# Splitting the first context by key groups, with its low part on VectorE and the values' weight split later

**Profile.** How to read it: one execution, slowest core, us unless ns; L and a number is a source line. 1 busy time by engine, 2 the same in 40 slices (tenths; PEclk the granted TensorE clock), 3 DMA queues, 4 the chain that set the end, 5 groups by cost and what they waited for, 6 DMA issues and landing times. The chain is left out here.

```text
span 1579.8 us, 54993 instructions
## 1 busy us (share of the span) xinstructions
PE 1490.8 (94%) x23996; PEld 1116.6 (71%) x23996; DVE 1076.4 (68%) x2186; ACT 989.6 (63%) x1741; POOL 299.5 (19%) x241
## 2 busy tenths in 40 slices
PE   4989999999999999999999999999998659999997
PEld 3557777777777777777777777777766438778776
DVE  5476766666666666667666666666788667777761
ACT  3456676766666666667666666666766355656552
POOL 4441112211111111122211111111210331111100
PEclk9999999999999999999999999999999769999999
DMA  6444444444444444444444444444431200000000
GB/s 209 131 134 119 122 117 124 118 116 111 133 127 109 109 115 118 121 118 122 122 111 129 131 109 109 111 122 117 116 95 28 81 1 8 7 8 8 8 8 14
DMA packets 84254, 150.74 MB, mean 95 GB/s; under 512 B 41744, under 2 KB 50208, under 8 KB 84016
## 3 DMA queue, kind: packets, MB, share of 16 engines
q1 hardware_dynamic: 82896, 146.65, 35.0%
q10 hardware_dynamic: 1120, 0.59, 0.1%
HBM read 64.29 MB, written 4.19 MB: 43 GB/s over the span
## 5 line engine op out<-in xcount | busy, mean ns | idle before, releaser
L763 DVE TENSOR_REDUCE mx<-ring 128x1 f32<-128x512 f32 x768 | 493.1, 685 | 168.6 <-PE ring L918 166.8
L727 ACT ACTIVATE PR<-sc 128x512 f32<-128x512 f32 (+1 forms) x832 | 451.4, 597 | 156.0 <-PE sc L946 147.8
L183 DVE SCALAR_TENSOR_TENSOR Kl<-ring,bk_c,Kh 128x512 f16<-128x512 f32 x240 | 152.2, 635 | 171.2 <-ACT Kh L178 170.9
L946 PEld LDWEIGHTS sc<-QS,KS 128*128 128x128 f16 (+1 forms) x3328 | 216.0, 99 | 73.2 <-ACT PR L727 2.4
L946 PE MATMUL sc<-QS,KS 128*128 128x128 f16 (+1 forms) x3328 | 255.4, 219 | 2.4 <-ACT PR L727 1.5
L918 PE MATMUL ring<-KS,QS 96*128 96x512 f16 x768 | 235.4, 382 | 2.9 <-DVE mx L763 2.8
L962 PE MATMUL out_ps<-PR,V 128*32 128x64 f32 x13312 | 233.2, 221 | 1.1 <-ACT PR L727 1.1
L962 PEld LDWEIGHTS out_ps<-PR,V 128*32 128x32 f32 x13312 | 196.7, 110 | 36.9 <-issue 23.0
L178 ACT ACTIVATE Kh<-ring,bk_c 128x512 f16<-128x512 f32 x240 | 139.7, 595 | 132.6 <-PE ring L156 132.6
L664 POOL TENSOR_TENSOR split<-ctx_w,split 128x1024 f16<-128x1024 f32 (+1 forms) x60 | 102.7, 1712 | 423.0 <-ACT split L690 412.0
L664 POOL TENSOR_TENSOR cTl<-ctx_w,cTh 128x1024 f16<-128x1024 f32 (+1 forms) x60 | 96.3, 1604 | 442.8 <-ACT cTh L690 438.2
(11 more groups left out here) (233 smaller groups left out, 2087.4 us busy)
## 6 DMA issues: line engine op xcount, KB each, us to landing
ctx_w<-in_ctx_T SPq DMA_DIRECT2D x32, 1601.0 KB, 7.2
KS<-Kh SPq DMA_DIRECT2D x512, 100.1 KB, 2.2
KS<-Kl SPq DMA_DIRECT2D x256, 100.1 KB, 2.2
QS<-q_rows SPq DMA_DIRECT2D x192, 16.0 KB, 1.9
xN<-in_x SPq DMA_DIRECT2D x4, 512.0 KB, 10.6
out_dram<-res SPq DMA_DIRECT2D x8, 256.0 KB, 2.1
q_rows<-qh SPq DMA_DIRECT2D x2, 512.0 KB, 2.6
q_rows<-ql SPq DMA_DIRECT2D x2, 512.0 KB, 3.1
```

The source lines that it names most:

```text
L183: return dve.scalar_tensor_tensor(Kl[:, o, w], bank[:, 0:GW[g]], bk_c[:, o:o + 1], Kh[:, o, w], ALU.add, ALU.subtract)
L727: act.activation(PR[p_buf(b, t)][0:m, 512 * (j % 2):512 * (j % 2) + 512], sc[j % SC][0:m, :], ACT.Exp).then_inc(exped, 1)
L763: dve.tensor_reduce(mx[:, p, g:g + 1], bank[:, :], AX.X, ALU.max).then_inc(out_ring["B"], 1)
L946: last = pe.matmul(sc[j % SC][0:r, P * i:P * i + P], KS[b.par][:, p, P * t:P * t + r], QS[b.n % 3][:, p, :], start=True, stop=True)
```

**Starting point.**

| | before |
|---|---|
| time, median of 3 runs | 1579.13 us (1578.75 to 1581.47) |
| profiled execution, its own time | 1581.61 us |
| its span | 1579.8 us |
| PE busy | 1490.8 us (94%) |
| DVE busy | 1076.4 us (68%) |
| ACT busy | 989.6 us (63%) |
| POOL busy | 299.5 us (19%) |
| first key matmul starts at | 17.51 us |
| setup's last key matmuls start at | 67.20 us |

**Task.**

```python
def xattn(Q, K, V, W_Q, b_Q, W_K, b_K, W_V, b_V, W_O, b_O):
    q = split_heads(Q @ W_Q + b_Q)
    k = split_heads(K @ W_K + b_K)
    v = split_heads(V @ W_V + b_V)
    scores = einsum('bhqd,bhkd->bhqk', q, k) * inv_sqrt_dk
    out = einsum('bhqk,bhkd->bhqd', softmax(scores), v)
    return combine_heads(out) @ W_O + b_O

x = x + xattn(layernorm(x), ctx_1024, ctx_1024, W_Q, b_Q, ...)
x = x + attn(layernorm(x), ...)      # time mixing
x = x + ffn(layernorm(x), ...)
```

**Patch.** The first context is loaded in four transfers, one for each key group, each with a semaphore of its own, and ScalarE casts a group when it is there. VectorE instead of GpSimd subtracts to form the low part of that context (the context of batch 1 stays with GpSimd). The keys' weight is issued first, then the keys' bias, then the values' weight; VectorE splits the keys' weight first, then forms the four low parts, and splits the values' weight after its second block of low keys. TensorE's first key matmul waits for the keys' weight alone, its first value matmul for the values' weight. Some semaphores are merged.

```diff
--- before.py
+++ after.py
@@ -325,12 +325,13 @@
         ps_q = [st.enter_context(nc.psum_tensor(f"ps_q{i}", [P, 512], F32)) for i in range(4)]
 
         bqs = sb("bqs", [P, NC], F32)
-        kv_in, ident_here, bias_in, wq_in, row_in = (
-            sem(n) for n in ("kv_in", "ident_here", "bias_in", "wq_in", "row_in"))
+        k_in, v_in, bias_in, wq_in, row_in = (
+            sem(n) for n in ("k_in", "v_in", "bias_in", "wq_in", "row_in"))
+        ctx_part = [sem(f"ctx_part{g}") for g in range(NG - 1)] + [ctx_full[0]]
         x_in = [sem(f"x_in{i}") for i in range(XC)]
         scaled = sem("scaled")
-        consts, split, ident16_set, spread_set = sem("consts"), sem("split"), sem("ident16_set"), sem("spread_set")
-        stat, aggr, eps_in, rstd_in, normed = sem("stat"), sem("aggr"), sem("eps_in"), sem("rstd_in"), sem("normed")
+        consts, split = sem("consts"), sem("split")
+        stat, aggr, rstd_in, normed = sem("stat"), sem("aggr"), sem("rstd_in"), sem("normed")
         turned, copied, q_ps, q_hi, q_lo = sem("turned"), sem("copied"), sem("q_ps"), sem("q_hi"), sem("q_lo")
         in_ring, out_ring, k_high, rows_set = keys.in_ring, keys.out_ring, keys.k_high, keys.rows_set
         k_uses = [(o, g) for o in range(NC) for g in range(NG)]
@@ -343,7 +344,9 @@
         with nc.Block() as block:
             @block.sync
             def _(sp):
-                sp.dma_start(ctxT[0][:, :, :], ctx_of(0)).then_inc(ctx_full[0], 16)
+                for g in range(NG):
+                    w = slice(512 * g, 512 * g + GW[g])
+                    sp.dma_start(ctxT[0][:, :, w], ctx_of(0)[:, :, w]).then_inc(ctx_part[g], 16)
                 for i in range(XC):
                     n = slice(XT * i, XT * i + XT)
                     sp.dma_start(xN[:, n, :], x_tiles[:, n, :]).then_inc(x_in[i], 16)
@@ -382,9 +385,7 @@
                 pool.wait_ge(rows_set, 1)
                 pool.memset(keys.KS[0][96:128, :, :].bitcast(F32), TWO_OF_256).then_inc(keys.k_rows_set[0], 1)
                 pool.wait_ge(keys.k_rows_set[0], 1)
-                split_ctx(0)
-                pool.wait_ge(ctx_split, NG)
-                pool.wait_ge(eps_in, 1)
+                pool.wait_ge(scaled, 1)
 
                 pool.tensor_tensor(rstd[:], veps[:], power[:], ALU.pow).then_inc(rstd_in, 1)
                 pool.wait_ge(rstd_in, 1)
@@ -402,37 +403,47 @@
                         dve.wait_ge(x_in[n // XT], 16)
                     dve.bn_stats(stats[:, n, :], xN[:, n, :]).then_inc(stat, 1)
 
-                dve.wait_ge(kv_in, 32)
-                dve.tensor_copy(wkh[:], wk_s[:]).then_inc(split, 1)
-                dve.tensor_copy(wvh[:], wv_s[:]).then_inc(split, 1)
-                dve.wait_ge(split, 2)
-                dve.tensor_tensor(wkl[:], wk_s[:], wkh[:], ALU.subtract).then_inc(split, 1)
-                dve.tensor_tensor(wvl[:], wv_s[:], wvh[:], ALU.subtract).then_inc(split, 1)
-                dve.wait_ge(bias_in, 48)
+                def low_ctx(g):
+
+                    w = slice(512 * g, 512 * g + GW[g])
+                    dve.wait_ge(ctx_high, g + 1)
+                    dve.tensor_tensor(cTl[0][:, :, w], ctxT[0][:, :, w], cTh[0][:, :, w],
+                                      ALU.subtract).then_inc(ctx_split, 1)
+
+                def halves(n, here, whole, high, low):
+                    dve.wait_ge(here, 16)
+                    dve.tensor_copy(high[:], whole[:]).then_inc(split, 1)
+                    dve.wait_ge(split, 2 * n + 1)
+                    dve.tensor_tensor(low[:], whole[:], high[:], ALU.subtract).then_inc(split, 1)
+
+                halves(0, k_in, wk_s, wkh, wkl)
+                for g in range(NG):
+                    low_ctx(g)
+                dve.wait_ge(bias_in, 64)
                 for i in range(nk):
                     keep_low(i)
+                    if i == 1:
+                        halves(1, v_in, wv_s, wvh, wvl)
                     statistics(2 * i)
                     statistics(2 * i + 1)
                 for n in range(NTT):
                     dve.wait_ge(stat, n + 1)
                     dve.bn_aggr(mv[:, n, :], stats[:, n, :]).then_inc(aggr, 1)
                 dve.wait_ge(aggr, NTT)
-                dve.tensor_scalar(veps[:], mv[:, :, 1], EPS, None, ALU.add).then_inc(eps_in, 1)
+                dve.tensor_scalar(veps[:], mv[:, :, 1], EPS, None, ALU.add).then_inc(scaled, 1)
                 dve.wait_ge(wq_in, 16)
-                dve.wait_ge(ident_here, 16)
                 dve.tensor_scalar(wq_s[:], wq_s[:], float(DK) ** -0.5, None, ALU.mult).then_inc(scaled, 1)
                 dve.tensor_scalar(bqs[:], bq_c[:], float(DK) ** -0.5, None, ALU.mult).then_inc(scaled, 1)
                 dve.wait_ge(rstd_in, 1)
                 for n in range(NTT):
                     dve.tensor_scalar(xn[:, n, :], xN[:, n, :], mv[:, n, 0:1], rstd[:, n:n + 1],
                                       ALU.subtract, ALU.mult).then_inc(normed, 1)
-                dve.tensor_copy(ident16[:], ident[:]).then_inc(ident16_set, 1)
+                dve.tensor_copy(ident16[:], ident[:])
                 spread_to = spread[:, :].rearrange("p (q e d) -> p q e d", e=2, d=DK)
                 unit = ident[:, :].rearrange("p (q r) -> p q r", q=4)
                 for e in range(2):
-                    dve.tensor_copy(spread_to[:, :, e, :], unit[:, :, DK - e:DK - e + 1].to_broadcast([P, 4, DK])
-                                    ).then_inc(spread_set, 1)
-                dve.wait_ge(scaled, 2)
+                    dve.tensor_copy(spread_to[:, :, e, :], unit[:, :, DK - e:DK - e + 1].to_broadcast([P, 4, DK]))
+                dve.wait_ge(scaled, 3)
                 for o in range(NC):
                     for n in range(NQ):
                         w = slice(512 * n, 512 * n + 512)
@@ -446,7 +457,9 @@
             def _(act):
                 def split_ctx(q, g):
                     w = slice(512 * g, 512 * g + GW[g])
-                    if g == 0:
+                    if q == 0:
+                        act.wait_ge(ctx_part[g], 16)
+                    elif g == 0:
                         act.wait_ge(ctx_full[q], 16)
                     act.copy(cTh[q][:, :, w], ctxT[q][:, :, w]).then_inc(ctx_high, 1)
 
@@ -458,14 +471,15 @@
                             act.wait_ge(keys.ks_full[p], 16 * 3)
                     high_keys(act, keys.Kh, ps_t[i % 4], bk_c, o, g).then_inc(k_high, 1)
 
-                for dst, src in ((wk_s, wk), (wv_s, wv)):
-                    act.dma_start(dst[:], src.rearrange("(c p) n -> p c n", p=P)).then_inc(kv_in, 16)
-                for dst, src in ((bq_c, bq), (bk_c, bk), (bv_c, bv)):
+                act.dma_start(wk_s[:], wk.rearrange("(c p) n -> p c n", p=P)).then_inc(k_in, 16)
+                act.dma_start(bk_c[:], bk).then_inc(bias_in, 16)
+                act.dma_start(wv_s[:], wv.rearrange("(c p) n -> p c n", p=P)).then_inc(v_in, 16)
+                for dst, src in ((bq_c, bq), (bv_c, bv)):
                     act.dma_start(dst[:], src).then_inc(bias_in, 16)
-                act.dma_start(ident[:], ident_in).then_inc(ident_here, 16)
+                act.dma_start(ident[:], ident_in).then_inc(bias_in, 16)
                 for g in range(NG):
                     split_ctx(0, g)
-                act.wait_ge(bias_in, 48)
+                act.wait_ge(bias_in, 64)
                 for i in range(nk):
                     keep_high(i)
                 for u in range(nv):
@@ -476,7 +490,7 @@
                         k = c * NQ + n
                         act.wait_ge(turned, k + 1)
                         act.copy(xnT[:, c, 512 * n:512 * n + 512], ps_q[k % 4][:, :]).then_inc(copied, 1)
-                act.wait_ge(scaled, 2)
+                act.wait_ge(scaled, 3)
                 for o in range(NC):
                     for n in range(NQ):
                         k = o * NQ + n
@@ -496,7 +510,7 @@
                     pe.wait_ge(ctx_split, NG * q + g + 1)
                     key_matmuls(pe, ps_t[i % 4], wkh, wkl, cTh[q], cTl[q], o, g).then_inc(in_ring["K"], 1)
 
-                pe.wait_ge(split, 4)
+                pe.wait_ge(split, 2)
                 for i in range(nk):
                     if i >= 4:
                         pe.wait_ge(out_ring["K"], i - 3)
@@ -506,8 +520,10 @@
                         pe.wait_ge(out_ring["K"], nk - 3 + u)
                     else:
                         pe.wait_ge(out_ring["V"], u - 3)
+                    if u == 0:
+                        pe.wait_ge(split, 4)
                     value_matmuls(pe, ps_t[(nk + u) % 4], wvh, wvl, cTh[0], cTl[0], u).then_inc(in_ring["V"], 1)
-                pe.wait_ge(ident_here, 16)
+                pe.wait_ge(bias_in, 64)
                 for c in range(NC):
                     for n in range(NQ):
                         k = c * NQ + n
@@ -518,7 +534,7 @@
                             last = pe.transpose(ps_q[k % 4][:, P * j:P * j + P], xn[:, 4 * n + j, P * c:P * c + P], ident[:])
```

(2 more changed lines are left out.)

**Effect.** Change in run time: -0.46%.

The kernel after took 1573.01 us (median of 6 runs, 1571.1 to 1574.13), against 1580.14 us for the kernel before in the same comparison: a ratio of 0.9954 (95% interval 0.9941 to 0.9967), 7.1 us faster. That is under half a percent, but the interval lies clear of 1. The profiled execution spans 1572.3 us against 1579.8.

The account below looks back on a forecast made before the run. TensorE bounds the kernel (94% busy), with nothing overlapping its first 17.5 us. An 8.6 us earlier first matmul less 1.3 for the values' split gives 7.3: 1579.1 - 7.3 = 1571.8 us, range 1569.3 to 1575.0.

Parts of the forecast that it names:

- What bounds the start: Kernel start: TensorE's first key matmul at 17.51 us waits for VectorE's four weight passes, 7.6 us beside GpSimd's low part.
- The lead: TensorE's first key matmul: claimed to start at 8.9 us instead of 17.51, 8.6 us earlier.
- The landing of the keys' weight: Start: the keys' weight estimated to land at 6 us, beside a context load of a third the size per group.
- that case: Start: if the weight had to wait until 8.4 us, first matmul at 11.3 and gain 6.2 us.
- the first weight pass: VectorE at the start: one of two keys' weight passes, each put at about 0.75 us by the undisturbed 128x512 pass.
- The values' split in VectorE's later stretch: VectorE between first low keys and statistics: two passes added, costing some 1.3 us, at most 1.5.
- The slow start of TensorE: First key matmuls: no term in the sum; the prediction only named a cold first key group of 2.5 us.
- What follows begins earlier by as much.: After the setup: a fixed string of work begins earlier, so the 7.3 us gained stays to the end.

**Why the prediction was right, and which of its terms were off.**

The forecast was 1571.8 us, 7.3 us faster; the kernel took 1573.0, 7.1 us faster (ratio 0.9954, interval 0.9941 to 0.9967). The sum was a lead of 8.6 us at TensorE's first key matmul less 1.3 us for VectorE's split of the values' weight, now done later. Below, KS is a tile with constant rows that GpSimd fills, rstd is the inverse deviation of x that GpSimd computes, and turns are TensorE's transposes of the normalized x. Point by point:

- **What bounds the start.** Said: TensorE waits for VectorE's four weight passes, long because GpSimd works beside them, and for both weights. Right, and it is the main cause of the outcome. VectorE now starts at 5.87 us instead of 9.87, and is 3.98 us from there to TensorE's first matmul instead of 7.64. With only the low part taken from GpSimd in the kernel before, the same four passes shrank from 7.6 to 2.0 us and the first matmul moved from 17.51 to 13.16. With the keys' weight then awaited alone and the values' weight split later it moved to 10.63, and with the context by groups as well to 9.85. The Trainium skill, page "SBUF — State Buffer", section "Who interferes with whom", says that a VectorE copy or cast in a two-port mode and a GpSimd instruction exclude each other on a shared pair of ports: the one that issues first holds it for its whole instruction. It also says that a VectorE operation with two inputs in SBUF contends with a GpSimd instruction that reads SBUF. The traces agree: a cast waited out GpSimd's fill of KS, which ended at 7.56 us, and ended itself at 7.84; with the fill elsewhere it took 0.43 us instead of 1.97. And a two-input subtraction took 2.49 us beside GpSimd's low passes and 0.69 without them.
- **The lead, said to be 8.6 us.** It was 7.66: 17.51 to 9.85. The landing of the keys' weight, estimated at 6, was at 5.87; with the context in one transfer again it was at 8.19. For that case the prediction had the first matmul at 11.3 and a gain of 6.2; it came at 10.63, as both weight passes then followed the fill and took 0.43 and 0.69 us. The term that missed is the first weight pass, put at 0.75 us: it took 1.97, as GpSimd's fill still ran. The prediction saw GpSimd's low part as VectorE's neighbour and forgot the fill, which stands before it in the same program. With the fill moved behind the normalization of x the first matmul came at 8.26.
- **The values' split in VectorE's later stretch, said to cost 1.3 us.** It cost 1.06, from 16.49 to 17.55.
- **The slow start of TensorE, which has no term in the sum and so was taken to be the same in both.** It was not: the first 14 key matmuls took 4.41 us in the trace before and 5.48 after, 1.07 us more. In a second trace of the kernel after they took 4.70. So 7.66 - 1.06 = 6.6 us is what the program's own part of the change is worth; the trace pair shows 5.6 of it at rstd and at the setup's end, and the second trace shows 6.4 at rstd (32.24 to 25.88) with a slow start 0.29 us longer than before's. Both give 6.65 once the slow start is added back. At the setup's end the second trace shows 7.8 (67.20 to 59.39), as its last 20 turns took 2.40 us and not 4.07.
- **"What follows begins earlier by as much."** Right for the attention loop in this pair of traces: 5.65 us at the loop's end as 5.6 at the setup's. In the tail 1.9 us came on top in this pair of traces, with TensorE's granted clock at 0.70 before and 1.00 after in the same 10 us of work. The time from the setup's last key matmul to the end was 1509.9 to 1512.6 us over eight traces, and the trace before had the longest. Of it, the part up to the loop's end was 1123.5 to 1125.6 us, longest with the low part alone moved to VectorE and with the values' split put early. With the context in one transfer again, and the tail's code unchanged, the same 10 us had a granted clock of 0.72 and this time was 1512.1; both traces of the kernel after had 1.00 there, and 1510.7 and 1511.3. So the slow stretch is not owed to the old kernel's tail. Whether each execution draws it or the setup's timing sets it stays open: the kernel before has one trace.

So the near agreement of 7.3 and 7.1 is in part luck. The lead was 0.94 us smaller than forecast and the split 0.24 cheaper, which makes 6.6; the other half microsecond of the measured 7.1 is not explained by the change and lies within what executions differ by. Two timed comparisons of the kernel after gave 7.1 and 6.4 us (1573.01 against 1580.14, 1573.97 against 1580.38), on both sides of 6.6.

The three edits replace each other rather than add up. The three are the low part on VectorE, the context by groups, and the keys' weight first with the values' split later. Moving the low part to VectorE brought 4.35 us at the first matmul when done alone, and 0.57 us with the other two in place, for then only one weight pass stands beside GpSimd's low passes. Taking back the context's groups cost 0.78 us there, and splitting the values' weight early 2.04 us, of which 0.97 reached rstd with the slow start taken out.

**What to carry to other kernels.**

Before pricing an operation of VectorE, list what GpSimd does in the same microseconds, fills included: here the same 128x512 cast took 0.43 us alone and about 2 beside either kind of GpSimd work. Where several edits shorten one wait, take each back alone, as the sum of their single gains says little. And compare two kernels at marks that the program fixes (here the first matmul) apart from those that TensorE's clock moves: two traces of one kernel differed by 2.2 us in a setup of 60 without any edit. Taking the length of the slow start off a later mark gave the same number in both traces (21.18 us).

**What the runs showed of the hardware that was not expected.**

- TensorE's slow start varies by execution. In one program, with the first matmul at 9.85 us both times, 14 matmuls of 128x512 took 5.48 and 4.70 us; over eight traces 4.41 to 5.55, where full speed would be 3.0. Matmuls started 0.43 us apart and then 0.216, as the two levels of 1.2 and 2.4 GHz give. TensorE had done nothing before the first of them. The profile's granted clock reads 1.00 from 9.85 to 14.50 us of the kernel after, over 12 matmuls, so this start has to be read from the matmuls themselves. The Trainium skill, "TensorE: Matmul & The Clock Gate", section "What's actually happening", says that the same kernel shows different numbers of slow matmuls from run to run; the two traces agree.
- The clock also fell in a stretch of short gaps, and not each time. Three groups of turns of xn with waits of about 0.6 us between them were followed by 20 turns that took 4.07 us in one trace of the kernel after and 2.40 in the other; with the step behind them that is 1.45 us. The mean granted clock over these turns is 0.58 in the first, mostly the level of 1.2 GHz, and 1.00 in the second, the level of 2.4 GHz. The rows have the columns us, PE, PEld, DVE, ACT, POOL, granted clock, DMA share, GB/s:

```profile
34.95:39.00 4.05, 4.05 (x20) 3.79 (x20) 0.28 (x3) 2.35 (x4) 0.00 (x0) 0.58 0.33 76
```

```profile
34.18:37.00 2.82, 2.40 (x20) 2.16 (x20) 0.29 (x3) 2.12 (x5) 0.00 (x0) 1.00 0.50 115
```

- The landing of a 256 KB weight on one queue depended on how the transfer on the other queue was cut: 7.4 to 7.7 us in three traces beside a context in one transfer (rows of 1601 keys), 4.8 to 5.2 in five beside groups of 512 keys. Its order in its own queue was first each time. Whether the length of the rows or the amount that is ahead in the other queue decides, no run separates.
